# Strips 6 and 7 projected together, with an alternating order of their ten loads

### What does this kernel compute?

```python
h = jnp.maximum(_layernorm(x, axis=-1), 0.0)               # 5120 x 64
u = par_u[0] * par_u[1] * (diag_u[:, None] * h[:2048] @ W_u) + h[:2048]
i = par_i[0] * par_i[1] * (diag_i[:, None] * h[2048:] @ W_i) + h[2048:]
e = jnp.concatenate([u, i], axis=0)
y = adj @ (adj.T @ e)
out = x + layernorm(y) * ln_gamma + ln_beta + h
```

### What was edited?

The pair of strips 6 and 7 is projected by the wide form as well (`WIDE` goes from 4 to 3; the loops of all engines follow this constant). The ten loads of this one pair are taken out of the loop and issued in the order `FIRST_WIDE`, pairs of (b, chunk). Before, the order was all five chunks of b = 0, then all five of b = 1. All other pairs keep that order.

```diff
-WIDE, WIDE_END = 4, PAIRS - 1
+WIDE, WIDE_END = 3, PAIRS - 1
+
+FIRST_WIDE = ((0, 0), (0, 1), (0, 2), (1, 0), (0, 3), (1, 1), (0, 4), (1, 2), (1, 3), (1, 4))
...
+                def load_next(i, b, c, released_by):
+                    sp.wait_ge(projected[released_by][c], i * TURN)
+                    if c < ROWS4:
+                        sp.wait_ge(turned[b][c], i * TURN)
+                    else:
+                        sp.wait_ge(last_moved[b], i * TURN)
+                    load(b, c, (i * 2 + b) * W)
+
                 def load_pair(i, released_by):
                     for b in range(2):
                         for c in range(CHUNKS):
...
-                with sp.Fori(1, WIDE + 1) as i:
+                            load_next(i, b, c, released_by(b))
+
+                with sp.Fori(1, WIDE) as i:
                     load_pair(i, lambda b: b)
+
+                for b, c in FIRST_WIDE:
+                    load_next(WIDE, b, c, b)

                 with sp.Fori(WIDE + 1, PAIRS) as i:
                     load_pair(i, lambda b: 0)
```

### What does the profiler show before the change?

How to read it: one execution, slowest core, us unless ns; L and a number is a source line. 1 busy time by engine, 2 the same in 40 slices (tenths; PEclk the granted TensorE clock), 3 DMA queues, 4 the chain that set the end, 5 groups by cost and what they waited for, 6 DMA issues and landing times.

```text
span 381.8 us, 9918 instructions
## 1 busy us (share of the span) xinstructions
PE 368.2 (96%) x4094; PEld 168.5 (44%) x4094; DVE 276.1 (72%) x270; ACT 214.4 (56%) x423; POOL 160.1 (42%) x165
## 2 busy tenths in 40 slices
PE   6898999999999999999999999999999999999992
PEld 6753545554545463334333333333343333635441
DVE  5997775998777676914992797299459928987436
ACT  4828755848546728128904960792388059573232
POOL 3899723614516426156024605150642336057005
PEclk9999999999999999999999999999999999999998
DMA  7999999999999999992999599979959995920003
GB/s 235 352 349 348 348 349 349 348 350 347 349 348 348 348 348 348 347 324 74 330 347 348 183 350 348 291 238 348 348 175 354 349 348 178 348 64 2 3 2 139
DMA packets 106080, 107.92 MB, mean 283 GB/s; under 512 B 2376, under 2 KB 104776, under 8 KB 106056
## 3 DMA queue, kind: packets, MB, share of 16 engines
q1 hardware_dynamic: 105760, 107.55, 88.2%
q10 hardware_dynamic: 296, 0.02, 0.1%
HBM read 106.25 MB, written 1.31 MB: 282 GB/s over the span
## 4 chain that ended last, share of the span: by engine, by line
PE 89%; SPq 4%; DMA 4%; DVE 2%; ACT 0%; issue 0%
PE banks L729 37%; PE banks L717 23%; PE banks L699 20%; PE banks L741 9%; DMA a_in<-in_adj_dram 4%; SPq L245 3%; DVE a_in L634 1%; PE banks L804 1%; SPq L237 1%; DVE var L626 0%; SPq L241 0%; SPq L240 0%; ACT a_in L463 0%; DVE a_in L638 0%; DVE a_in L621 0%
## 5 line engine op out<-in xcount | busy, mean ns | idle before, releaser
L546 DVE STREAM_TRANSPOSE at<-a_in 128x1024 f32<-128x1024 f32 x160 | 183.7, 1211 | 30.2 <-issue 23.2
L299 POOL TENSOR_TENSOR moved<-a_in,zero_sb 32x512 f32<-32x512 f32 x120 | 123.9, 1032 | 187.6 <-DMA a_in<-in_adj_dram 179.9
L729 PE MATMUL banks<-at,t_rep 32*64 32x512 f32 x2560 | 140.9, 589 | 0.0
L412 ACT COPY moved<-a_in 32x512 f32<-32x512 f32 x200 | 123.1, 616 | 20.9 <-DMA a_in<-in_adj_dram 16.1
L729 PEld LDWEIGHTS banks<-at,t_rep 32*64 32x64 f32 x2560 | 55.4, 132 | 83.7 <-issue 82.9
L699 PE MATMUL banks<-a_in,e_sb 128*64 128x256 f32 x800 | 88.8, 380 | 1.9 <-DMA a_in<-in_adj_dram 1.9
L717 PE MATMUL banks<-a_in,e_sb 128*64 128x512 f32 x400 | 86.7, 592 | 0.0
L424 ACT COPY tT_q<-tT_sb 32x256 f32<-32x256 f32 x160 | 64.5, 403 | 21.2 <-DVE tT_sb L559 17.7
L699 PEld LDWEIGHTS banks<-a_in,e_sb 128*64 128x64 f32 x800 | 56.5, 137 | 36.8 <-issue 6.6
L417 ACT COPY tT_hi<-banks 64x256 f32<-64x256 f32 x20 | 7.4, 369 | 98.2 <-PE banks L717 65.7
L717 PEld LDWEIGHTS banks<-a_in,e_sb 128*64 128x64 f32 x400 | 28.5, 137 | 57.4 <-issue 57.4
(11 more groups left out here) (51 smaller groups left out, 92.9 us busy)
## 6 DMA issues: line engine op xcount, KB each, us to landing
a_in<-in_adj_dram SPq DMA_DIRECT2D x100, 1024.0 KB, 9.8
resid<-in_x_dram SPq DMA_DIRECT2D x5, 256.0 KB, 4.0
out_dram<-a_in SPq DMA_DIRECT2D x5, 256.0 KB, 2.0
at<-in_L_gnn_W_u_dram SPq DMA_DIRECT2D x2, 16.0 KB, 3.5
at<-in_L_gnn_W_i_dram SPq DMA_DIRECT2D x2, 16.0 KB, 3.1
at<-in_L_gnn_par_u_dram ACTq DMA_DIRECT2D x1, 0.0 KB
at<-in_L_gnn_par_i_dram ACTq DMA_DIRECT2D x1, 0.0 KB
at<-in_L_gnn_diag_u_dram ACTq DMA_DIRECT2D x1, 8.0 KB, 3.9
```

Source lines behind the costliest of these rows:

```text
L299: gp.tensor_tensor(dst, src, zero, ALU.subtract).then_inc(last_moved[b], 1)
L412: s.copy(dst, src).then_inc(last_moved[b], 1)
L546: v.transpose(dst, src).then_inc(turned[b][g], TURN // 2)
L729: ins = t.matmul(acc[h * D:(h + 1) * D, a, :], t_rep[a * Q:(a + 1) * Q, b, (k - a) % KQ, :], rows, start=(begin and k == 0), stop=(end and ...
```

### How fast was the old version?

| | before |
|---|---|
| median of 3 runs | 383.57 us (383.37 to 383.64) |
| profiled execution: its own time, span | 383.6 us, 381.8 us |
| TensorE busy | 368.2 us, 96% of the span |
| VectorE, ScalarE, GpSimd busy | 72%, 56%, 42% |
| chain of waits, share of TensorE | 89% |
| chain: lines 729, 717, 699, 741 | 37%, 23%, 20%, 9% |
| adj loads, time from issue to landing | 100 of 1 MB, median 9.8 us |
| DMA rate in the slices from 10 to 162 us | 347 to 352 GB/s |
| granted TensorE clock, mean | 0.996 |

### What was predicted before the run?

TensorE was taken to bound the kernel around strips 6 and 7. From 383.57 us, 0.40 us saved by the wide projection and 0.10 us of added stall gave 383.3 us, with a range of 382.9 to 384.2 us.

### Faster or slower?

The edit hardly moved the run time (+0.31%).

The kernel became slower: 384.77 us (384.38 to 385.25, 8 runs) against 383.53 us (383.37 to 383.95, 8 runs) before, a ratio of 1.0031 with a 95% interval of 1.0022 to 1.004. The predicted range ended at 384.2 us.

The account below looks back on a forecast made before the run.

Parts of the forecast that it names:

- A wide projection saves 0.40 us against two single ones: TensorE at strips 6 and 7: one wide projection takes 17.17 us, two single ones 17.57 us, so 0.40 us less.
- Strip 7's chunks 0 to 4 are wanted at 116.5, 120.0, 123.4, 126.8 and 130.2 us: Wide projection of strips 6 and 7: starts at 116.52 us and uses two chunks every 3.43 us.
- The loads run at a steady rate: Loads of strips 6 and 7: one lands every 3.04 us, strip 7's chunk 2 at about 123.5 us, without slack.
- The term of 0.1 us: Wide projection of strips 6 and 7: an expected stall of about 0.1 us at strip 7's chunk 2.
- The issue of strip 7's chunk 0 at fourth place doesn't break the loads: Load issue, two places earlier: the buffer is free by about 101 us, some 7 us before its transfer is due.
- The next pairs lose nothing: Next pair: the odd strip's first buffer is turned later, at about 145 us, as in later wide pairs, at no loss.
- The way to slower: Strip 7's loads land unevenly, chunk 2 or 3 about 1.5 us late: 384.7 us; slower by over 0.2% had chance 0.14.

### Why was the prediction wrong?

The main cause: TensorE now enters the loop of wide projections 35 us earlier, so the 16 KB instruction fetch that runs 9 us ahead of this loop passes at 107.3 us instead of 142.4 us, while the ten loads of strips 6 and 7 are under way at 348 GB/s. A load lands in 16 parts and can be used with the last of them. The fetch delays one of the parts that already came last: the load whose transfer spans it is whole at 109.49 us instead of 108.25 us, 7 us before the wide projection starts. As the transfer engines have no idle time, that part stays late for every load behind it; a second fetch, at 117.8 us, adds 0.3 us to the 1.24. Strip 7's chunk 2 lands at 124.83 us instead of 123.30 us. It was wanted at about 123.3 us, so TensorE stood still for 1.66 us, and the kernel took 384.77 us instead of 383.53; 383.3 us had been predicted.

That it is the fetch and not the new order, two runs show together. With the new order but single projections the fetch stayed at 142.5 us and chunk 2 landed at 123.27 us. With the whole change, but TensorE's code 432 instructions shorter, the fetch was gone from 107 us, chunk 2 landed at 123.34 us, there was no stall in the profiled execution, and the time was 383.73 us beside 383.78 us of the kernel before. With the wide projection but the old order the fetch was at 107.7 us and the tenth load 1.7 us late (131.05 against 129.32 us, 0.5 of it from before the fetch).

Point by point:

- *A wide projection saves 0.40 us against two single ones.* Right: with TensorE's code made shorter, where nothing stalled, the stretch from strip 6's first matmul to that of strips 10 and 11's projection took 69.39 us against 69.83 before, 0.44 less.
- *Strip 7's chunks 0 to 4 are wanted at 116.5, 120.0, 123.4, 126.8 and 130.2 us.* Right to 0.3 us: TensorE began at 116.22 us and was through chunk 1 at 123.3 us; with chunk 2 loaded sixth, it was through chunk 3 at 130.3 us.
- *The loads run at a steady rate, one every 3.04 us, so chunk 2 lands at 123.5 us and costs 0.1 us.* This step failed. The rate was steady, and the estimate fits the kernel before (123.30 us), but a load's landing is that of its last part, and the landing times were carried over as if nothing else used the transfer engines. The term of 0.1 us measured 1.66 us idle, 1.9 us on the projection's length. Strip 7's chunk 0 had 5 us of slack and still had 3.7 (112.51 against 116.2 us); chunk 2 had none.
- *The issue of strip 7's chunk 0 at fourth place doesn't break the loads, as its buffer is free at 101 us.* Right: issued at 101.53 us, no gap in the rate. The chain of waits passes through this issue and through VectorE, since it follows what came last at each step; it doesn't say that the step could not have come later. Where the loads did break there, in the kernel with strip 4's projection and with it VectorE's turn of strip 5 moved back by 6 us, the rate fell to 241 GB/s in that stretch.
- *The next pairs lose nothing.* Right: 34.67 us a pair, as before.
- *The way to slower: chunk 2 or 3 about 1.5 us late, 384.7 us.* This is what happened, to 0.1 us, but slower by over 0.2% had got a chance of only 0.14. The text named no cause for it, though the kernel before had it on record 35 us further on: from 129.54 to the next copy of GpSimd that waits for a load, five loads took 16.3 us instead of 15.2.

The other half of the cause is the order. With strip 7's chunk 2 as the sixth load instead of the eighth and its chunk 1 as the fifth, the loads were nearly as late (the tenth 1.24 us instead of 1.54), but TensorE waited only 0.43 us, for the tenth, and the kernel took 383.96 us beside 383.65 of before. Even without the fetch the most to be won was 0.40 us, 0.1% of the time.

The Trainium skill says on its page "Runtime: NRT & Kernel Launch", section "Instruction fetch mechanics", that instructions come in blocks of 16 KiB over a DMA queue and that crossing a block is mostly hidden; the trace agrees on the block (one packet of 16 KB), and no row shows TensorE waiting for instructions, but the data loads behind the fetches were whole 1.2 to 1.5 us later. On the Trainium skill's page "DMA: Bandwidth & Descriptors", section "Why a DMA increments its semaphore by 16 and not by 1", it says that up to 16 engines finish a transfer independently and that only the full count means landed; the trace agrees: the parts of chunk 2 came from 121.31 to 124.83 us.

### What carries over to other kernels?

When transfers run without a gap, a landing time read from the kernel before holds only as long as the code stays where it is: moving a loop moves its instruction fetches, and each is a transfer among the loads. Look for them in the DMA queues' lines, window by window, and give a load that a tightly fed engine waits for some slack (1.7 us would have done here), or order the loads so that only the last is tight. To tell late issue from a late part, look at the rate: late issue left a gap in it here (241 GB/s), the late part did not (348).

### What did the runs show of the hardware?

- A 16 KB fetch is recorded with 1.08 to 1.16 us while the loads run without a pause, and makes one of the 16 parts of a load later by about as much; the lag stays while the engines are busy and is gone when the queue has run dry (from first to last part 3.17 us ahead of the pause at 145 us in the changed kernel, 0.54 us behind it).
- In all five kernels where the ninth 16 KB fetch met loads without a pause before it (the kernel before and the changed one, and those with the new order alone, the wide projection alone, and chunk 2 as the sixth load), it made the last part later still, by 0.9 to 1.4 us; the fetches before it, at 36 to 98 us, had left the time from first to last part near 2 us. In the changed kernel eight of the 16 parts came within the last 0.4 us after eight fetches. It looks as if the fetches go round a fixed set of engines and the ninth meets the first one's again. The records don't name the engines, so this stays open.
- After a stall of 1.99 us TensorE's granted clock was at its lower level (1.2 GHz) for 3.4 us in the profiled execution with the wide projection alone, and the projection took 1.74 us longer than without a stall; after the stall of 1.66 us in the changed kernel it stayed at full (2.4 GHz). In this, executions of one kernel differ: of the four runs with the wide projection alone three had a mean granted clock of 0.991 and about 387.2 us, one 0.997 and 385.5 us.
